# The first cross attention's output product in two parts: three products of 256 columns for four fp32 passes

## The chip, the cores and the metric

One core of a Trainium2 chip (trn2) runs the whole program. The metric is the device time of one launch in microseconds, as the median of the runs; lower is better. A profile of one further execution goes with each kernel. Its engines are named as the profile names them: PE is TensorE's matrix products and PEld its weight loads, DVE is VectorE, ACT ScalarE, POOL GpSimd, SP the sync engine that issues most transfers.

## The reference

The program is a small perceiver: 32 samples of 64 tokens with 256 features, and for each sample 256 context rows. Six stages follow one another, each adding to x:

```
x = x + L0_xattn(layernorm(ctx), layernorm(x))      # the stage that is changed
x = x + L0_attn(layernorm(x));   x = x + L0_ffn(layernorm(x))
x = x + L1_xattn(layernorm(x), ctx, mask)
x = x + L1_attn(layernorm(x));   x = x + L1_ffn(layernorm(x))
```

The first stage, with 16 heads of 64 features:

```
x = layer_norm(x, ln_m_g, ln_m_b);  lat = layer_norm(latents, ln_l_g, ln_l_b)
q = lat @ Wq
kv = concatenate([x, lat], axis=1) @ Wkv;  k, v = split(kv, 2)
dots = einsum('bhid,bhjd->bhij', q, k) * scale       # 64 queries, 256 + 64 keys
attn = softmax(dots)
out = einsum('bhij,bhjd->bhid', attn, v)
return out.reshape(b, m, heads * dim_head) @ Wout    # the product that is changed
```

All inputs and outputs are fp32.

## The kernel before

Each stage is a function with its own block of programs, one for each engine, written out by hand and tied together by semaphores. What an engine does, and in which order, is the order of the calls in its program; no scheduler moves anything. The change is in `cross_attention_0` alone.

The stage walks over steps. A step (`n`) is one sample and four of its heads: two tiles of 128 query rows, `h` = 0 and 1, against 320 keys. There are 128 steps; two steps, for two samples, are a *unit* (`U`, 64 of them), and two units share the weights of their four heads (`kk`, 32 of them). The keys are not projected: the queries are multiplied with Wk first (`begin_qk`, giving `qk`), and the values come from the weighted sums of the context rows (`weigh_rows`, giving `u`) through Wv (`heads_out`, giving `o`) and then through Wout (`add_out`, giving `y`), which DVE adds to `x_sb`.

Eight steps make one *body* (`t` = 0 to 7 in the code, slots t0 to t7 here), four bodies one trip of the loop; the first trip is written out, three more are a loop on each engine. What an engine does in one slot (`slot`):

- PE: transposes the weights of attention of this step (`turn_e`, L324), computes the scores of the next step (`scores`, L336, which in an odd slot waits first for `qk_lo` of the even slot before), then in an even slot `begin_qk` (L360) and `heads_out` (L374), in an odd one a query projection (`project_q`, t1 and t5 only), a transpose of the next group's tile (`turn_hat`, L389), at t3 one of the latents, and `add_out` (L383); last `weigh_rows` (L411, L414), which waits for `e_T_lo`.
- ACT: the high parts of the transposed weights (L477), `u` (L481), two exponentials (L485), then in an even slot the high part of `qk` (L490) and `o` (L495), in an odd one q (L499, t1 and t5), the tile's high parts (L524, L526), the high part of wq (L532, t3 and t7).
- DVE: `e_T_lo`, the low parts of the transposed weights (L124), the two maxima (L586), two normalisations (L590 to L593), then in an even slot the tile's normalisation (L99, L102) and `qk_lo` (L124), and at t0 and t2 something of the latents; in an odd one the tile's low part (L124), the add of `y` to `x_sb` (L647), the statistics of the next tile, at t1 and t3 something of the latents, and at t3 and t7 the low part of wq.
- POOL: the square roots of the normalisations and the low part of the tile's rows.
- SP: the loads of context tiles and of wk, wv, wq and wo, each behind a wait for the last reader of the buffer.

Nearly all products have operands in two parts of a shorter float32 format: `hi` is the rounded value, `lo` the remainder (`remainder`, L122 to L124), and `split_matmul` (L111 to L119) adds hi x hi, hi x lo and lo x hi. `begin_qk`, `heads_out` and `add_out` use plain fp32. `y` and `o` lie in one bank, `yo_ps`.

## Time and profile before

| | us |
|---|---|
| runs | 1928.43, 1933.37, 1933.71 |
| median | 1933.37 |
| profiled execution | 1929.31 |
| its span, first to last instruction | 1927.6 |
| PE busy in the span | 1715.6 (89%) |
| DVE busy in the span | 1260.4 (65%) |
| ACT busy in the span | 847.5 (44%) |

The stage that is changed takes the first 875 us or so. An engine's busy time over the whole span is a mean over stages with different limits, so the rows below are all of this stage. A row of the order of time gives the start of an instruction (or of several of one kind, then with their number), its length, the engine, the line, what is written and what it is written from; a bracket at the end is the time for which the engine stood idle before it, and who ended that. The matrix engine works in a pipeline, so its rows overlap and the distance from start to start tells more than the length.

### The profile page before, as it was taken

To read this page: it belongs to the slowest core of one execution; us is meant where nothing else is said; L and a number is where in the kernel's file an instruction comes from. 1 tells how busy PE (TensorE), PEld (TensorE's weight loads), DVE (VectorE), ACT (ScalarE), POOL (GpSimd) and SP (SyncE) were. 2 spreads that over 40 slices of the span, in tenths; PEclk is the share of its full clock that TensorE was granted. 3 is DMA by queue.
4 is the path that set the end of the run, shared out by engine and by line. 5 is a ranking of instruction groups with operands and counts; after the bars stand their busy time and mean duration, and the time that the engine had idled before them with its cause. 6 is when DMAs were issued, how large, how long until landed. Compare 5 with 4: busy or idle time off the path is not lost. (4 is left out here: it accounts for less than half of the span.)

```text
span 1927.6 us, 36824 instructions
## 1 busy us (share of the span) xinstructions
PE 1715.6 (89%) x12429; PEld 1485.5 (77%) x12430; DVE 1260.4 (65%) x3206; ACT 847.5 (44%) x1949; POOL 535.1 (28%) x615
## 2 busy tenths in 40 slices
PE   4999999999999999996899678899797898737998
PEld 3999999998999899994677568889553455536997
DVE  6888888887888788885466456445344588832332
ACT  3666666665666565662443134443232333402232
POOL 3111111111111111113233363455211555321111
PEclk8999999999999999997899869999898999858999
DMA  4121212221112112222000010000652300192110
GB/s 124 47 62 61 61 59 61 58 58 44 59 57 60 46 53 61 62 61 77 1 0 0 1 45 12 12 23 0 194 175 67 135 1 0 44 335 73 49 53 26
DMA packets 86049, 116.54 MB, mean 60 GB/s; under 512 B 10332, under 2 KB 58503, under 8 KB 85769
## 3 DMA queue, kind: packets, MB, share of 16 engines
q1 hardware_dynamic: 82794, 107.49, 18.1%
q0 software_dynamic: 2384, 6.31, 0.9%
q8 instruction: 87, 1.43, 0.3%
q10 hardware_dynamic: 720, 0.79, 0.2%
q14 instruction: 64, 0.52, 0.1%
HBM read 97.48 MB, written 13.28 MB: 57 GB/s over the span
## 5 line engine op out<-in xcount | busy, mean ns | idle before, releaser
L477 ACT CAST x_e_T_hi<-x_e_T_ps 128x384 fp32r<-128x384 f32 x256 | 110.5, 483 | 230.4 <-PE x_e_T_ps L324 230.4
L108 POOL TENSOR_SCALAR x_rstd<-x_mv 128x1 f32<-128x1 f32 (+1 forms) x71 | 19.4, 273 | 668.4 <-DVE x_mv L84 668.3
L124 DVE TENSOR_TENSOR x_e_T_lo<-x_e_T_ps,x_e_T_hi 128x384 fp32r<-128x384 f32 x256 | 130.9, 552 | 75.2 <-ACT x_e_T_hi L477 74.1
L485 ACT ACTIVATE x_e<-x_s_ps,x_neg_max 128x320 f32<-128x320 f32 x258 | 136.0, 527 | 92.5 <-DVE x_neg_max L586 88.4
L336 PE MATMUL x_s_ps<-x_xn_T_hi,x_qk_hi 128*128 128x320 f32 x516 | 172.9, 335 | 4.0 <-DVE x_qk_lo L124 4.0
L336 PE MATMUL x_s_ps<-x_xn_T_hi,x_qk_lo 128*128 128x320 f32 x516 | 161.9, 314 | 0.0
L336 PE MATMUL x_s_ps<-x_xn_T_lo,x_qk_hi 128*128 128x320 f32 x516 | 161.6, 313 | 0.0
L411 PE MATMUL x_u_ps<-x_e_T_hi,x_xn_hi 128*128 128x256 f32 x512 | 151.0, 317 | 0.0
L586 DVE TENSOR_REDUCE x_neg_max<-x_s_ps 128x1 f32<-128x320 f32 x258 | 125.4, 486 | 23.9 <-PE x_s_ps L336 22.5
L411 PE MATMUL x_u_ps<-x_e_T_hi,x_xn_lo 128*128 128x256 f32 x512 | 132.4, 281 | 0.0
L2632 ACT ACTIVATE m_xT<-m_bank,m_b 128x128 f32 x184 | 49.9, 383 | 158.9 <-PE m_bank L2585 158.9
L324 PE MATMUL x_e_T_ps<-ident,x_p 128*128 128x128 f32 x768 | 106.5, 275 | 8.0 <-issue 8.0
L124 POOL TENSOR_TENSOR m_h_lo<-m_h_raw,m_h_hi 128x1024 fp32r<-128x1024 f32 x32 | 81.4, 2546 | 93.9 <-ACT m_h_hi L1381 93.9
L592 DVE TENSOR_SCALAR x_p<-x_e,x_share 128x320 f32<-128x320 f32 x258 | 100.7, 390 | 9.1
L411 PEld LDWEIGHTS x_u_ps<-x_e_T_hi,x_xn_hi 128*128 128x128 f32 x512 | 96.7, 189 | 12.5 <-issue 10.8
L336 PEld LDWEIGHTS x_s_ps<-x_xn_T_hi,x_qk_hi 128*128 128x128 f32 x516 | 99.3, 192 | 4.4 <-issue 4.4
L411 PE MATMUL x_u_ps<-x_e_T_lo,x_xn_hi 128*128 128x256 f32 x512 | 102.1, 281 | 0.0
L336 PEld LDWEIGHTS x_s_ps<-x_xn_T_lo,x_qk_hi 128*128 128x128 f32 x516 | 99.5, 193 | 0.0
L336 PEld LDWEIGHTS x_s_ps<-x_xn_T_hi,x_qk_lo 128*128 128x128 f32 x516 | 99.0, 192 | 0.0
L411 PEld LDWEIGHTS x_u_ps<-x_e_T_hi,x_xn_lo 128*128 128x128 f32 x512 | 96.9, 189 | 1.6
L2214 POOL TENSOR_TENSOR s_k_diag<-s_qk_T,s_own 128x512 f32<-128x512 f32 x68 | 77.7, 1173 | 62.5 <-PE s_bank L2358 53.9
L324 PEld LDWEIGHTS x_e_T_ps<-ident,x_p 128*128 128x128 f32 x768 | 87.8, 141 | 8.8 <-issue 8.8
(431 smaller groups left out, 4908.1 us busy)
## 6 DMA issues: line engine op xcount, KB each, us to landing
m_w<-L_ffn_W SPq DMA_DIRECT2D x16, 1024.0 KB, 15.1
x_wq_raw<-w SPq DMA_DIRECT2D x34, 256.0 KB, 3.5
x_raw<-ctx SPq DMA_DIRECT2D x66, 128.0 KB, 2.1
x_wv<-w SPq DMA_DIRECT2D x32, 256.0 KB, 3.0
x_wo<-w SPq DMA_DIRECT2D x32, 256.0 KB, 2.7
x_wk<-w SPq DMA_DIRECT2D x32, 256.0 KB, 2.9
x_keys_T<-ctx_T SPq DMA_DIRECT2D x4, 2048.0 KB, 10.0
x_rows<-ctx SPq DMA_DIRECT2D x4, 2048.0 KB, 15.8
```

Of the source, the lines that this page charges most:

```text
L108: step.wait(nc.gpsimd.tensor_scalar(rstd[:, 0:n], mv[:, 0:n, 1], EPS, 1.0, ALU.add, ALU.mult))
L124: return eng.tensor_tensor(lo, x, hi.bitcast(F32), ALU.subtract)
L324: last = nc.tensor.transpose(e_T_ps[:, h, P * c:P * (c + 1)], p[:, h, P * c:P * (c + 1)], ident[:, :])
L336: last = nc.tensor.matmul(s_ps[:, h, 0:ALLK], qk[w_part][:, h, c, m % 2, :], xn_T[k_part][:, g, b, c, :], start=c == at == 0, stop=c == C ...
L411: nc.tensor.matmul(dst, xn[w_part][:, g, b, c, cols], e_T[e_part][:, c, :, :].rearrange("p h n -> p (h n)"), start=at == 0, stop=False)
L477: nc.scalar.copy(e_T[0][:, :, h, :], e_T_ps[:, h, 0:3 * P].rearrange("p (c n) -> p c n", c=3)).then_inc(e_T_hi, 1)
L485: nc.scalar.activation(e[:, h, :], s_ps[:, h, 0:ALLK], ACT.Exp, bias=neg_max[:, h:h + 1], accum_out=total[:, h:h + 1]).then_inc(exp_ready, 1)
L586: nc.vector.tensor_reduce(neg_max[:, h:h + 1], s_ps[:, h, 0:ALLK], X, ALU.max, negate=True).then_inc(max_ready, 1)
L592: nc.vector.tensor_scalar(p[:, h, 0:ALLK], e[:, h, :], share[:, h:h + 1], None, ALU.mult)
L2214: last = nc.gpsimd.tensor_tensor(k_diag[:, j % 2, b, half, :, :], keys.unsqueeze(1).to_broadcast([P, HALF, S]), own[:, :].unsqueeze(2).to_ ...
L2632: last = nc.scalar.activation(h_T[:, bass.ds(j % 2, 1), f, :].rearrange("p h n -> p (h n)"), bank[1 + f // 4][:, P * (f % 4):P * (f % 4 + ...
```

## The change

`add_out` calls `split_matmul` with both operands in two parts. For that, `o_T` becomes a pair: ACT writes the high part where it wrote `o_T` (`store_o`), and DVE writes the remainder right behind `qk_lo` in each even slot (`rest_of_o`). wo becomes a pair, `wo_parts`, once for two units: ACT rounds it at t1 and t5 behind the tile's row copy (`split_wo_hi`), DVE writes the remainder there behind the add of `y`. The high part may be written only when the earlier products are done (`y_mm`) and the last low part is finished (`wo_lo`). SP now loads wo one use ahead, behind `wo_lo` in place of `y_mm`. `add_out` waits for `wo_lo` and `o_lo` where it waited for the load and for ACT.

```diff
-        u_T, o_T = sb("u_T", [P, C, 2, 2, P]), sb("o_T", [P, 2, P])
+        u_T, o_T, wo_parts = sb("u_T", [P, C, 2, 2, P]), parts("o_T", [P, 2, P]), parts("wo_parts", [P, 2, D])
...
-                        if not (begins and half == 0):
-                            passes(y_mm, 2 * (kk + half))
-                            load_w(wo, 3, 2 * jj + half, wo_loaded)
+                        passes(wo_lo, kk + half + 1)
+                        load_w(wo, 3, 2 * jj + half + 1, wo_loaded)
...
                 def add_out(U, half):
                     if half == 0:
-                        pe.wait_ge(wo_loaded, 16 * (U // 2 + 1))
-                    pe.wait_ge(o_sb, U + 1)
+                        pe.wait_ge(wo_lo, U // 2 + 1)
+                    pe.wait_ge(o_lo, U + 1)
                     for pair in range(2):
-                        last = nc.tensor.matmul(y_ps, o_T[:, pair, :], wo[:, pair, :], start=pair == 0, stop=pair == 1)
+                        last = split_matmul(nc, y_ps, [t[:, pair, :] for t in o_T], [t[:, pair, :] for t in wo_parts], pair == 0, pair == 1)
                     last.then_inc(y_mm, 1)
...
                 def store_o(U):
                     act.wait_ge(o_mm, U + 1)
-                    nc.scalar.copy(o_T[:, :, :].rearrange("p r n -> p (r n)"), o_ps).then_inc(o_sb, 1)
+                    nc.scalar.copy(o_T[0][:, :, :].rearrange("p r n -> p (r n)"), o_ps).then_inc(o_sb, 1)
+
+                def split_wo_hi(kk):
+                    act.wait_ge(wo_loaded, 16 * (kk + 1))
+                    if not (isinstance(kk, int) and kk == 0):
+                        act.wait_ge(y_mm, 2 * kk)
+                        act.wait_ge(wo_lo, kk)
+                    nc.scalar.copy(wo_parts[0][:, :, :], wo[:, :, :]).then_inc(wo_hi, 1)
...
+                        if m % 4 == 1:
+                            split_wo_hi(2 * j + t // 4)
...
+                def rest_of_o(U):
+                    dve.wait_ge(o_sb, U + 1)
+                    remainder(nc.vector, o_T[1][:, :, :].rearrange("p r n -> p (r n)"), o_ps, o_T[0][:, :, :].rearrange("p r n -> p (r n)")).then_inc(o_lo, 1)
...
                         rest_of_qk(BODY * LOOP // 2 * gg + m // 2 + 1)
+                        if not (begins and m < 2):
+                            rest_of_o(BODY * LOOP // 2 * gg + m // 2 - 1)
...
                             nc.vector.tensor_tensor(y_tile, y_tile, y_ps, ALU.add).then_inc(y_added, 1)
+                        if m % 4 == 1:
+                            kk = 2 * j + t // 4
+                            dve.wait_ge(wo_hi, kk + 1)
+                            remainder(nc.vector, wo_parts[1][:, :, :], wo[:, :, :], wo_parts[0][:, :, :]).then_inc(wo_lo, 1)
                         tile_stats(i + 1, (at + 1) % 2)
...
+                rest_of_o(UNITS - 1)
                 dve.wait_ge(y_mm, UNITS)
```

On DVE in a slot t1, from the tile's low part to the next slot's `e_T_lo`, the kernel before has:

```order
L124 TENSOR_TENSOR x_xn_T_lo<-x_ab_ps,x_xn_T_hi 128x2x128
L647 TENSOR_TENSOR x_sb<-x_sb,x_yo_ps 128x256
L81 BN_STATS x_stats<-x_raw 128x6
L84 BN_AGGR x_mv<-x_stats 128x2
L91 TENSOR_SCALAR x_x_hat<-x_sb,x_x_mv,x_x_rstd 128x256
L81 BN_STATS x_x_stats<-x_x_hat 128x6
L84 BN_AGGR x_x_mv<-x_x_stats 128x2
L124 TENSOR_TENSOR x_e_T_lo<-x_e_T_ps,x_e_T_hi 128x3x128 x2
```

The changed kernel has the same place as follows, with the low part of wo behind the add:

```order
L124 TENSOR_TENSOR x_xn_T_lo<-x_ab_ps,x_xn_T_hi 128x2x128
L663 TENSOR_TENSOR x_sb<-x_sb,x_yo_ps 128x256
L124 TENSOR_TENSOR x_wo_parts_lo<-x_wo,x_wo_parts_hi 128x512
L81 BN_STATS x_stats<-x_raw 128x6
L84 BN_AGGR x_mv<-x_stats 128x2
L91 TENSOR_SCALAR x_x_hat<-x_sb,x_x_mv,x_x_rstd 128x256
L81 BN_STATS x_x_stats<-x_x_hat 128x6
L84 BN_AGGR x_x_mv<-x_x_stats 128x2
L124 TENSOR_TENSOR x_e_T_lo<-x_e_T_ps,x_e_T_hi 128x3x128 x2
```

So all that DVE does in the rest of the slot stands behind one more instruction. Next DVE at t2, in the kernel before, from `qk_lo` to the maxima of t3:

```order
L124 TENSOR_TENSOR x_qk_lo<-x_ab_ps,x_qk_hi 128x2x8x64
L99 SCALAR_TENSOR_TENSOR x_lat<-x_x_hat,x_x_mv,x_gl 128x256
L102 SCALAR_TENSOR_TENSOR x_lat<-x_lat,x_x_rstd,x_bl 128x256
L124 TENSOR_TENSOR x_e_T_lo<-x_e_T_ps,x_e_T_hi 128x3x128 x2
L586 TENSOR_REDUCE x_neg_max<-x_s_ps 128x1 x2
```

and in the changed one:

```order
L124 TENSOR_TENSOR x_qk_lo<-x_ab_ps,x_qk_hi 128x2x8x64
L124 TENSOR_TENSOR x_o_T_lo<-x_yo_ps,x_o_T_hi 128x256
L99 SCALAR_TENSOR_TENSOR x_lat<-x_x_hat,x_x_mv,x_gl 128x256
L102 SCALAR_TENSOR_TENSOR x_lat<-x_lat,x_x_rstd,x_bl 128x256
L124 TENSOR_TENSOR x_e_T_lo<-x_e_T_ps,x_e_T_hi 128x3x128 x2
L596 TENSOR_REDUCE x_neg_max<-x_s_ps 128x1 x2
```

The low part of o stands behind `qk_lo` and ahead of the latents' normalisation and of `e_T_lo`.

## Rows read from the trace of the kernel before

**Rows 1.** Windows: busy us (instructions) of PE, PEld, DVE, ACT, POOL; clock; DMA; GB/s

```profile
200.00:400.00 200.00, 200.00 (x1749) 191.07 (x1747) 166.09 (x461) 122.85 (x306) 35.98 (x68) 1.00 0.20 59
450.00:460.00 10.00, 6.61 (x51) 5.89 (x52) 3.70 (x12) 3.69 (x9) 1.33 (x3) 0.83 0.02 7
```

**Rows 2.** Order of time (start, length us) on PE, scores of odd slots

```profile
302.52 0.40 PE L336 MATMUL x_s_ps<-x_xn_T_hi,x_qk_hi 128*128 128x320 f32 x1
...
315.99 0.40 PE L336 MATMUL x_s_ps<-x_xn_T_hi,x_qk_hi 128*128 128x320 f32 x1
...
328.25 0.40 PE L336 MATMUL x_s_ps<-x_xn_T_hi,x_qk_hi 128*128 128x320 f32 x1
...
353.72 0.40 PE L336 MATMUL x_s_ps<-x_xn_T_hi,x_qk_hi 128*128 128x320 f32 x1
```

**Rows 3.** Order of time on DVE, t1 to t0 of the next body

```profile
306.89 0.42 DVE L124 TENSOR_TENSOR x_xn_T_lo<-x_ab_ps,x_xn_T_hi 128x256 fp32r<-128x256 f32 x1 [0.40 <-ACT x_xn_T_hi L524]
307.23 0.41 DVE L647 TENSOR_TENSOR x_sb<-x_sb,x_yo_ps 128x256 f32 x1
307.56 0.42 DVE L81 BATCH_NORM_STATS2 x_stats<-x_raw 128x6 f32<-128x256 f32 x1
...
309.84 1.02 DVE L124 TENSOR_TENSOR x_e_T_lo<-x_e_T_ps,x_e_T_hi 128x384 fp32r<-128x384 f32 x2 [0.27 <-ACT x_e_T_hi L477]
...
314.30 1.22 DVE L124 TENSOR_TENSOR x_qk_lo<-x_ab_ps,x_qk_hi 128x1024 fp32r<-128x1024 f32 x1
...
316.46 1.01 DVE L124 TENSOR_TENSOR x_e_T_lo<-x_e_T_ps,x_e_T_hi 128x384 fp32r<-128x384 f32 x2
...
321.56 0.68 DVE L124 TENSOR_TENSOR x_wq_lo<-x_wq_raw,x_wq_hi 128x512 fp32r<-128x512 f32 x1
322.15 1.02 DVE L124 TENSOR_TENSOR x_e_T_lo<-x_e_T_ps,x_e_T_hi 128x384 fp32r<-128x384 f32 x2
...
326.61 1.22 DVE L124 TENSOR_TENSOR x_qk_lo<-x_ab_ps,x_qk_hi 128x1024 fp32r<-128x1024 f32 x1
...
335.57 1.02 DVE L124 TENSOR_TENSOR x_e_T_lo<-x_e_T_ps,x_e_T_hi 128x384 fp32r<-128x384 f32 x2 [1.53 <-ACT x_e_T_hi L477]
...
342.19 1.02 DVE L124 TENSOR_TENSOR x_e_T_lo<-x_e_T_ps,x_e_T_hi 128x384 fp32r<-128x384 f32 x2 [0.94 <-ACT x_e_T_hi L477]
...
352.03 1.22 DVE L124 TENSOR_TENSOR x_qk_lo<-x_ab_ps,x_qk_hi 128x1024 fp32r<-128x1024 f32 x1
```

**Rows 4.** Order of time on PE, t1: output product and the matmuls behind

```profile
306.01 1.03 PE L383 MATMUL x_yo_ps<-x_wo,x_o_T 128*128 128x256 f32 x4
...
307.00 0.28 PE L411 MATMUL x_u_ps<-x_e_T_hi,x_xn_lo 128*128 128x256 f32 x1
307.12 0.28 PE L411 MATMUL x_u_ps<-x_e_T_hi,x_xn_hi 128*128 128x256 f32 x1
```

**Rows 5.** Order of time on PEld, t1: weight loads of the query product

```profile
304.49 0.19 PEld L119 LDWEIGHTS x_ab_ps<-x_xn_T_hi,x_wq_lo 128*128 128x128 f32 x1
304.60 0.19 PEld L116 LDWEIGHTS x_ab_ps<-x_xn_T_hi,x_wq_hi 128*128 128x128 f32 x1
```

**Rows 6.** Order of time on ACT, t1 and t3

```profile
306.49 0.37 ACT L524 CAST x_xn_T_hi<-x_ab_ps 128x256 fp32r<-128x256 f32 x1
306.74 0.42 ACT L526 CAST x_xn_hi<-x_hat 128x256 fp32r<-128x256 f32 x1
...
319.60 0.43 ACT L526 CAST x_xn_hi<-x_hat 128x256 fp32r<-128x256 f32 x1
319.90 0.64 ACT L532 CAST x_wq_hi<-x_wq_raw 128x512 fp32r<-128x512 f32 x1
```

**Rows 7.** Order of time on DVE, first slot of the stage

```profile
46.03 1.22 DVE L124 TENSOR_TENSOR x_qk_lo<-x_ab_ps,x_qk_hi 128x1024 fp32r<-128x1024 f32 x1
```

**Rows 8.** Order of time on PE, the scores behind it

```profile
47.40 0.39 PE L336 MATMUL x_s_ps<-x_xn_T_hi,x_qk_hi 128*128 128x320 f32 x1 [1.54 <-DVE x_qk_lo L124]
```

**Rows 9.** Page, part 6, loads of wo: count, KB, us to landing

```profile
x_wo<-w SPq DMA_DIRECT2D x32, 256.0 KB, 2.7
```

More of the change, by code:

```diff
@@ L221, in cross_attention_0 @@
         e_T_mm, e_T_hi, e_T_lo, u_mm, u_sb, o_mm, o_sb, y_mm, y_added = (sem(n) for n in ("e_T_mm", "e_T_hi_sb", "e_T_lo_sb", "u_mm", "u_sb", "o_mm", "o_sb", "y_mm", "y_added"))
+        o_lo, wo_hi, wo_lo = sem("o_lo_sb"), sem("wo_hi"), sem("wo_lo")
         dve_step, pool_step = sem("dve_step"), sem("pool_step")
@@ L315, in _ @@
                 sp.wait_ge(wk_loaded, 16 * (1 + loads))
+                sp.wait_ge(wo_loaded, 16 * (1 + loads))
                 sp.wait_ge(moved, 64 * (STEPS // BODY))
```

## Prediction

> **What bounds the kernel now.** The change lies in one of the kernel's six stages, the first cross attention, so I read that stage alone. First its windows: in 200 us of it TensorE is busy for all 200 us, at the granted clock 1.00 (2.4 GHz), VectorE for 166 us, ScalarE for 123 us [rows 1]. So TensorE sets the pace, and what is taken off it is taken off the run as long as nothing else is late. Next the order of time, engine by engine, over one body of eight slots, t0 to t7, 51.2 us long (353.72 - 302.52, the scores of one t1 to those of the next [rows 2]); there are 16 bodies. An even slot computes scores, a query-key product and a value product; an odd slot computes scores, transposes a tile and adds one output product. The rows are of the body whose t1 begins at about 302 us.
>
> What the reader is to see there is that VectorE's 83% is not even. Before e_T_lo, its first work of a slot, it waits 1.53 us at t6 and 0.94 us at t7, 0.27 us at t2, and at t3 and t4 not at all [rows 3]: from t2 to the end of t4 VectorE is a second engine without room. And it has a deadline there: the scores of each odd slot wait for qk_lo of the slot before.
>
> **What TensorE gains.** From the first record of the product to the second matmul behind it is 307.00 - 306.01 = 0.99 us; less the 0.12 us by which the next 256-column product of two parts follows, 0.87 us are the product's [rows 4]. The new one is six matmuls of that kind: 6 x 0.12 = 0.72 us. The gain is 0.15 us a product, 0.6 us a body; for 64 products 9.6 us, if nothing else is late.
>
> The new product loads weights six times, 0.19 us each. In the query product, which has this form already, such loads start 0.11 us apart and overlap [rows 5], so I keep 0.72. Did they not overlap, the product would take 6 x 0.19 = 1.14 us, 0.27 us more than now; that is a rival below. The Trainium skill, "Perfetto Trace Analysis", section Identifying the Most-Contended Engine, would have TensorE judged by the busy share of its weight loads rather than of its matmuls, which speaks for that rival; the rows speak against it.
>
> **What VectorE and ScalarE take on.** Each price by the nearest row:
> - wo's high part on ScalarE: 0.64 us, as wq's of the same shape [rows 6]. It stands in t1 and t5 behind the tile's row copy, which starts at 306.74; the instruction behind such a copy follows 319.90 - 319.60 = 0.30 us after it. So it can run from 307.04 to 307.68. It also waits for the product of its own slot: six matmuls from 306.01, the last begun at 306.61 and 0.28 us long, so 306.89. Behind it ScalarE waits for the next slot's transposes (as VectorE then waits for ScalarE, [rows 3]), so it costs ScalarE nothing.
> - wo's low part on VectorE: the next instruction follows 322.15 - 321.56 = 0.59 us behind its start, as with wq's [rows 3]. VectorE is ready for it at 307.56 and must wait for ScalarE's 307.68. The hand-over costs 0.03 us (the tile's high part ends at 306.49 + 0.37 = 306.86, its low part begins at 306.89 [rows 3, 6]), so it starts at 307.71 and the slot's rest begins at 308.30 instead of 307.56: 0.74 us late. Bounds: 0.59 us with no wait; and 1.01 us if the product counts as done only at the end of its present record, 306.01 + 1.03 = 307.04, and each hand-over costs 0.15 us (307.19, copy to 307.83, start at 307.98). 0.15 us is what TensorE took in the one place where it stood for VectorE: qk_lo ended at 46.03 + 1.22 = 47.25, the scores began at 47.40 [rows 7, 8]. I take 0.74, since rows of these two engines in this slot give it.
> - o's low part on VectorE, in every even slot right behind qk_lo: as the tile's low part, 256 columns out of the same kind of memory, 307.23 - 306.89 = 0.34 us [rows 3]. It is wanted by the product most of a slot later, so only its length counts.
> - o's high part on ScalarE is the copy that stood there before. The load of wo is issued one use ahead, behind wo's low part; it lands 2.7 us after its issue [rows 9] and is wanted four slots later. On the sync queue the wait in t1 and t5 is passed about 0.7 us later than before; behind it stands the load of a tile that waits for t2 or t6 anyway. Nothing.
> - The loop's code on TensorE is 64 matmuls longer. At a jump back TensorE idles some 3.4 us (10.00 less 6.61) [rows 1]; were that to grow with the code, by a few per cent, it would be 0.1 us each time. Nothing.
>
> **The chain, t1 to t5.** From the start of e_T_lo to the start of qk_lo it is 314.30 - 309.84 = 4.46 us at t2 and 326.61 - 322.15 = 4.46 us at t4, so a late start is handed on whole [rows 3].
> - t2: 0.74 less the 0.27 us that VectorE idled: e_T_lo is 0.47 us late. qk_lo ends at 314.30 + 0.47 + 1.22 = 315.99; the scores of t3 can start 0.15 us later, at 316.14. They started at 315.99 [rows 2], and TensorE, 0.15 us ahead by the product of t1, could be there at 315.84. It waits 0.30 us.
> - Behind qk_lo come o's low part, 0.34 us, then the latents' normalisation, then e_T_lo of t3, at 316.46 + 0.81. From there to e_T_lo of t4 it is 5.69 us without a wait, so that one too is 0.81 us late.
> - t4: qk_lo ends at 326.61 + 0.81 + 1.22 = 328.64, and the scores of t5 start at 328.79 instead of 328.25 [rows 2]: 0.54 us later than before. What TensorE saved at t1 and t3 is gone, and more.
> - From t5 on VectorE has room again: it idled 1.53 us before t6, where now 0.74 come in t5, and 0.94 us before t7, where 0.34 come in t6. So the products of t5 and t7 are true gains, 2 x 0.15 = 0.30 us. What is late next is qk_lo of t0: at its former 352.03 + 1.22 + 0.15 = 353.40 [rows 3] it still comes before the scores of the next t1, which could move from 353.72 to 353.57. No wait, with 0.17 us to spare.
>
> A body: +0.54 - 0.30 = +0.24 us. 16 bodies: +3.8 us. At the stage's end o's low part, 0.42 us and a hand-over of 0.03, stands ahead of the last product: 0.45 - 0.15 = +0.3 us. Sum: +4.1 us. TensorE computes 9.6 us less and waits some 13 us more.
>
> The sum was made against the profiled execution, 1929.3 us (its span is 1927.6). The three timed runs go from 1928.4 to 1933.7 with the median at 1933.4, so that execution stands at their low end; I add to the middle between the two, 1931.3: **1935.4 us**. A change of less than 0.3% (5.8 us) can't be told from none here.
>
> **Rivals.**
> - VectorE keeps up. If t2 to t4 had some 0.7 us more room than the rows say, the scores would never wait, and the run would gain the 9.6 us: 1921.7 us. For it: VectorE is busy for only 83% of the stage. Against it: no wait before e_T_lo at t3 and t4, so there is nothing to take.
> - wo's split is one chain through three engines, and VectorE stands in it. By the upper bound above t1 is 1.01 instead of 0.74 us late; each body loses 0.27 us more, 0.51 us, and the run 16 x 0.51 + 0.3 = 8.5 us: 1939.8 us, slower than before. It decides from 0.36 us a body on. For it: the hand-over to TensorE did take 0.15 us. Against it: that from ScalarE to VectorE doesn't.
> - The waits cost TensorE its clock. At the loop's jump back, with 3.4 us idle in 10, the mean clock was 0.83 [rows 1], which is 1.7 us of full speed. Once a body that is 16 x 1.7 = 27 us: with the 4.1 us, 1962 us. Against it: the two waits of a body are 0.3 and 0.7 us.
> - The change doesn't do what it says: the weight loads set the split product's pace, and 64 x 0.27 = 17 us are lost: 1948.6 us. Against it: the 0.12 us between such matmuls all through this stage.
>
> **How the numbers follow.** Forecast 0.54, VectorE keeps up 0.11, the chain through three engines 0.30, clock 0.02, weight loads 0.03. The forecast's own range is 1930 to 1939. The range of 1926 to 1943 takes in the chain and half of the way to the first rival; that rival and the two dear ones, 0.16, are left out. Faster 0.12: the first rival and a little of the forecast. Slower 0.33: the last three, less what of the chain stays under 0.36 us a body, and the upper end of the forecast. Same 0.55.
>
> **What would show it.** In the profile after: six matmuls a product, in about 0.72 us; waits of TensorE on x_qk_lo in every body, some 0.3 us at t3 and 0.7 us at t5, and none at t1 and t7; no idle time of VectorE before e_T_lo at t2; wo's low part starting 0.15 us behind the point at which VectorE was ready. A body should take 51.4 us instead of 51.2. Wrong would be no wait of TensorE on x_qk_lo (then the first rival), waits at all four odd slots, or a wait of TensorE for o's or wo's low part.

## The result, and the profile after

Five runs of the changed kernel have their median at 1920.18 us (1915.89 to 1920.69), five of the kernel before at 1930.18 us. The ratio is 0.9948, with a 95% interval of 0.9932 to 0.9964: 10 us faster. The forecast was 1935.4 us with a range of 1926 to 1943; the time lies outside the range, on the side that was given a chance of 0.12.

The head of the profile page after, its span and the first line of its part 1 (busy time, share of the span, instructions):

```profile
span 1917.6 us, 37301 instructions
...
PE 1706.8 (89%) x12557; PEld 1476.3 (77%) x12558; DVE 1297.7 (68%) x3302; ACT 852.3 (44%) x1981; POOL 534.2 (28%) x615
```

TensorE is busy 8.8 us less and VectorE 37 us more than the 1715.6 and 1260.4 us before. Where the 10 us come from is read from the starts of the scores, slot by slot, in both traces. From the first t1 of the stage to its last scores it is 866.35 - 47.40 = 818.95 us before and 855.95 - 47.36 = 808.59 after: 10.4 us, so the whole difference lies in this stage. It falls into four parts (lengths of bodies from the scores of one t1 to those of the next; there are fifteen such lengths, 0 to 14, and a last piece from the sixteenth t1 to the stage's last scores):

| part of the stage | before | after | difference, us |
|---|---|---|---|
| body 0 and the end | | | +0.2 |
| bodies 1 to 3, in the written-out trip | 51.21 each | 50.53 each | -2.0 |
| nine looped bodies without a jump | 51.20 each | 51.18 each | -0.1 |
| two looped bodies with the jump back | 57.47, 57.58 | 53.35, 53.33 | -8.4 |

The forecast was +0.24 us for each of 16 bodies, and nothing for the jump. So two things need a cause: the jump back, which nothing in the change seems to touch, and the written-out trip, which behaves otherwise than the loop.

**The jump.** Order of time on TensorE of the kernel before (start, length, in brackets the idle time ahead and what ended it), behind the first jump back:

```profile
450.50 0.33 PE L324 MATMUL x_e_T_ps<-ident,x_p 128*128 128x128 f32 x1 [1.39 <-issue]
453.72 0.97 PE L324 MATMUL x_e_T_ps<-ident,x_p 128*128 128x128 f32 x5 [2.89 <-issue]
```

The same place of the kernel after, at its two jumps, and its window there beside that of [rows 1] (core time, busy us of PE, PEld, DVE, ACT, POOL, granted clock, DMA):

```profile
448.85 0.87 PE L325 MATMUL x_e_T_ps<-ident,x_p 128*128 128x128 f32 x6 [1.85 <-issue]
...
655.19 0.87 PE L325 MATMUL x_e_T_ps<-ident,x_p 128*128 128x128 f32 x6 [1.33 <-issue]
```

```profile
447.00:457.00 10.00, 8.15 (x78) 7.56 (x78) 6.81 (x19) 4.61 (x12) 1.70 (x3) 1.00 0.08 19
```

Before, TensorE waits twice for "issue", that is for nothing the profile shows: 1.39 us, then one transpose, then 2.89 us. In the 10 us from 450 us its granted clock was 0.83 [rows 1], between its two levels of 1.2 and 2.4 GHz. After, it waits once, for 1.85 us, and the clock stays at 1.00. A jump costs 57.47 - 51.20 = 6.3 us before and 53.35 - 51.18 = 2.2 us after. Of the 6.3 us the two waits are 4.28; a clock of 0.83 over 10 us is, as an estimate, another 1.7 us of full speed.

**The looped body.** Scores of t1, t3, t5 and the next t1 after, which answer to [rows 2]:

```profile
300.52 0.40 PE L337 MATMUL x_s_ps<-x_xn_T_hi,x_qk_hi 128*128 128x320 f32 x1
...
313.89 0.41 PE L337 MATMUL x_s_ps<-x_xn_T_hi,x_qk_hi 128*128 128x320 f32 x1
...
326.54 0.42 PE L337 MATMUL x_s_ps<-x_xn_T_hi,x_qk_hi 128*128 128x320 f32 x1 [0.33 <-DVE x_qk_lo L124]
...
351.70 0.40 PE L337 MATMUL x_s_ps<-x_xn_T_hi,x_qk_hi 128*128 128x320 f32 x1
```

The body takes 351.70 - 300.52 = 51.18 us. Shifted by the 2.00 us by which this body begins earlier, t5 starts at 328.54 where it stood at 328.25: 0.29 us later than before, and the wait on x_qk_lo is there. The rest of the chain on VectorE, which answers to [rows 3]:

```profile
305.24 0.41 DVE L663 TENSOR_TENSOR x_sb<-x_sb,x_yo_ps 128x256 f32 x1
305.72 0.69 DVE L124 TENSOR_TENSOR x_wo_parts_lo<-x_wo,x_wo_parts_hi 128x512 fp32r<-128x512 f32 x1
306.33 0.42 DVE L81 BATCH_NORM_STATS2 x_stats<-x_raw 128x6 f32<-128x256 f32 x1
...
308.19 0.99 DVE L124 TENSOR_TENSOR x_e_T_lo<-x_e_T_ps,x_e_T_hi 128x384 fp32r<-128x384 f32 x2
...
313.75 0.42 DVE L124 TENSOR_TENSOR x_o_T_lo<-x_yo_ps,x_o_T_hi 128x256 fp32r<-128x256 f32 x1
...
315.11 1.02 DVE L124 TENSOR_TENSOR x_e_T_lo<-x_e_T_ps,x_e_T_hi 128x384 fp32r<-128x384 f32 x2
...
325.26 1.22 DVE L124 TENSOR_TENSOR x_qk_lo<-x_ab_ps,x_qk_hi 128x1024 fp32r<-128x1024 f32 x1
```

e_T_lo has lost its idle time at t2 and is 308.19 + 2.00 - 309.84 = 0.35 us late, at t3 0.65 us; qk_lo of t4 ends at 326.48, and the scores begin 0.06 us behind it. The product itself, which answers to [rows 4]:

```profile
303.94 0.36 PE L116 MATMUL x_yo_ps<-x_wo_parts_hi,x_o_T_hi 128*128 128x256 f32 x1
304.14 0.28 PE L117 MATMUL x_yo_ps<-x_wo_parts_lo,x_o_T_hi 128*128 128x256 f32 x1
...
304.62 0.28 PE L119 MATMUL x_yo_ps<-x_wo_parts_hi,x_o_T_lo 128*128 128x256 f32 x1
304.74 0.28 PE L412 MATMUL x_u_ps<-x_e_T_hi,x_xn_hi 128*128 128x256 f32 x1
```

From the second on its six matmuls are followed by the next one after 0.12 us, the first after 0.20; slots with a product and no wait are 0.14 to 0.20 us shorter.

**The written-out trip.** There bodies 1 to 3 are 0.68 us shorter and no wait of TensorE on x_qk_lo is found. VectorE in t1 and t2 of such a body, before and after:

```profile
104.16 0.18 DVE L84 BATCH_NORM_AGGREGATE x_x_mv<-x_x_stats 128x2 f32<-128x6 f32 x1
105.01 1.02 DVE L124 TENSOR_TENSOR x_e_T_lo<-x_e_T_ps,x_e_T_hi 128x384 fp32r<-128x384 f32 x2 [0.67 <-ACT x_e_T_hi L477]
```

```profile
104.96 0.18 DVE L84 BATCH_NORM_AGGREGATE x_x_mv<-x_x_stats 128x2 f32<-128x6 f32 x1
105.06 0.99 DVE L124 TENSOR_TENSOR x_e_T_lo<-x_e_T_ps,x_e_T_hi 128x384 fp32r<-128x384 f32 x2
```

Before, VectorE idles 0.67 us ahead of e_T_lo at t2, where in the looped body of [rows 3] it was 0.27. After, wo's low part fits into that time: e_T_lo starts where it did. The rows also show what an idle time in brackets is worth: where nothing is waited for, e_T_lo follows the start of the aggregation by 0.10 us, not by its 0.18, so the room was 0.75 us here, and 0.35 in the looped body.

### The profile page after: what moved, and what is told of

It is laid out like the page before. It is cut to its first block and busy times, and to the rows that moved or that the text cites. A ratio compares the mean times of both kernels' runs of the same rounds, so it can differ in the third digit from the quotient of the medians.

```text
span 1917.6 us, 37301 instructions
## 1 busy us (share of the span) xinstructions
PE 1706.8 (89%) x12557; PEld 1476.3 (77%) x12558; DVE 1297.7 (68%) x3302; ACT 852.3 (44%) x1981; POOL 534.2 (28%) x615
## 3 DMA queue, kind: packets, MB, share of 16 engines
q8 instruction: 87, 1.43, 0.3%
## 5 line engine op out<-in xcount | busy, mean ns | idle before, releaser
L412 PE MATMUL x_u_ps<-x_e_T_hi,x_xn_hi 128*128 128x256 f32 x512 | 139.1, 294 | 0.0
L596 DVE TENSOR_REDUCE x_neg_max<-x_s_ps 128x1 f32<-128x320 f32 x258 | 120.9, 485 | 14.4 <-PE x_s_ps L337 13.0
L602 DVE TENSOR_SCALAR x_p<-x_e,x_share 128x320 f32<-128x320 f32 x258 | 104.8, 406 | 9.1
L2606 PEld LDWEIGHTS m_bank<-m_x_T,x_sb 128*128 128x128 f32 x736 | 87.3, 195 | 4.6 <-issue 2.6
```

The lines of the kernel that those rows point to most:

```text
L412: nc.tensor.matmul(dst, xn[w_part][:, g, b, c, cols], e_T[e_part][:, c, :, :].rearrange("p h n -> p (h n)"), start=at == 0, stop=False)
L596: nc.vector.tensor_reduce(neg_max[:, h:h + 1], s_ps[:, h, 0:ALLK], X, ALU.max, negate=True).then_inc(max_ready, 1)
L602: nc.vector.tensor_scalar(p[:, h, 0:ALLK], e[:, h, :], share[:, h:h + 1], None, ALU.mult)
L2606: last = nc.tensor.matmul(bank[1 + f // 4][:, P * (f % 4):P * (f % 4 + 1)], w1_now[:, par, c, P * f:P * (f + 1)], x_T[:, c, :], start=c == ...
```

## The experiments

**Theories.** Theory 1 has two halves. Each product gains 0.17 us, and in the loop alone VectorE's deadline from t2 to t4 takes it back; and the jump's shorter wait has nothing to do with the product, it comes from where TensorE's code lies: the change puts 60 more instructions ahead of the loop and 64 into it. The rivals: the jump is shorter because TensorE is held back by VectorE there (A), or the product's gain is simply what is measured (B), or the loop's own length and content set the jump (C).

In the times below a thing must be known: between the stage's last scores and the end of the span the traces take from 1051 to 1062 us, in kernels that differ nowhere there. So two runs can be some us apart for that alone, and each verdict on the stage is read from the trace, from the scores of its first t1 to its last scores:

| kernel | stage in the trace, us | median, us | ratio to before |
|---|---|---|---|
| before | 818.95 | 1927.8 to 1930.2 | 1 |
| changed | 808.59 | 1920.2 | 0.9948 [0.9932, 0.9964] |
| changed, no low parts | 800.49 | 1906.1 | 0.9885 [0.9870, 0.9899] |
| before, low parts alone | 821.15 | 1925.6 | 0.9997 [0.9985, 1.0009] |
| before, 1 more ahead | 818.63 | 1927.9 | 1.0001 [0.9990, 1.0012] |
| before, 4 more | 810.42 | 1920.6 | 0.9958 [0.9943, 0.9972] |
| before, 8 more | 811.02 | 1916.5 | 0.9948 [0.9931, 0.9965] |
| before, 60 more | 812.03 | 1919.2 | 0.9953 [0.9940, 0.9967] |
| before, 64 more | 811.04 | 1918.6 | 0.9951 [0.9936, 0.9965] |
| before, 128 more | 810.58 | 1924.0 | 0.9979 [0.9966, 0.9992] |
| before, 240 more | 817.23 | 1947.7 | 1.0103 [1.0085, 1.0122] |
| before, 256 more | 818.77 | 1954.2 | 1.0128 [1.0104, 1.0153] |
| changed, 4 more | 809.05 | 1917.1 | 0.9941 [0.9926, 0.9956] |
| changed, 132 more | 808.67 | 1922.2 | 0.9967 [0.9953, 0.9980] |
| changed, 196 more | 818.26 | 1943.0 | 1.0077 [1.0056, 1.0097] |
| changed, wo's low part on GpSimd | 814.42 | 1919.8 | 0.9966 [0.9952, 0.9980] |
| changed, written out | 796.37 | 1904.4 | 0.9874 [0.9857, 0.9891] |
| before, written out | 806.43 | 1909.9 | 0.9915 [0.9899, 0.9930] |

The short instructions of the placing runs take time themselves where there are many: with 60 or 64 the first t1 begins at 47.1 and 46.9 us (47.4 before), with 128 at 52.8, with 256 at 72.6. That is why the totals of the last rows are high; the stage column is free of it.

**Without the low parts.**

```
-  last = split_matmul(nc, y_ps, [t[:, pair, :] for t in o_T], [t[:, pair, :] for t in wo_parts], ...)
+  last = split_matmul(nc, y_ps, [o_T[0][:, pair, :]] * 2, [wo_parts[0][:, pair, :]] * 2, ...)
-  rest_of_o(BODY * LOOP // 2 * gg + m // 2 - 1)
-  remainder(nc.vector, wo_parts[1][:, :, :], wo[:, :, :], wo_parts[0][:, :, :]).then_inc(wo_lo, 1)
```

> The changed kernel without the low parts: VectorE computes no remainder of o or wo, and the product's six matmuls read the high parts in their place (so the output product is that of the high parts alone). TensorE's code is as long, and lies where it does, in the changed kernel. Theory 1 (VectorE's deadline from t2 to t4 costs each looped body what the product gains, and the jump back of the loop became shorter for another reason, where the code lies): every body is 0.70 to 0.76 us shorter than before, in the loop too, no wait of TensorE on x_qk_lo at t3 and t5, the jump's slots as in the changed kernel (7.3, 6.7 us); 1930.2 - 16 x 0.73 - 8.3 = about 1910 us. Rival A (the jump is shorter because TensorE is held back by VectorE there): the jump's slots are as in the kernel before (10.2, 8.1 us), about 1918 us. Rival B (VectorE keeps up anyway): nothing to gain beyond the changed kernel, 1920 us.

This kernel leaves out both remainders, and its waits for them become waits for the high parts. As all three matmuls of a split product then read the high parts, it adds hi x hi three times, and not once as the expectation has it: its output product is another, and what it shows is the time alone.

Measured: looped bodies of 50.53 us, as in the written-out trip, 0.68 us less than before (a little under the 0.70 to 0.76 expected); jumps as in the changed kernel. Waits of TensorE from 100 to 830 us (us in total, times, longest):

```profile
PE x_e_T_ps L325 <- issue: 2.9, 2, 1.5
PE x_s_ps L337 <- DVE x_qk_lo L124: 0.8, 2, 0.5
```

In the changed kernel each of the twelve looped bodies has a wait on x_qk_lo at t5; here two waits are left, each in a slot behind a jump. So it is VectorE's added work that costs the looped bodies the product's gain, and rivals A and B fall: VectorE does not hold anything back here, and the jump is short all the same.

**The low parts alone.**

```
+  def rest_of_o(U):
+      dve.wait_ge(o_sb, U + 1)
+      remainder(nc.vector, spare_o[...], o_ps, o_T[...]).then_inc(o_lo, 1)
+  remainder(nc.vector, spare_wo[:, :], k["ones"][:, :], k["ones"][:, :])
-  pe.wait_ge(o_sb, U + 1)
+  pe.wait_ge(o_lo, U + 1)
```

> The kernel before, with VectorE's added work alone: a remainder of 256 columns behind qk_lo in every even slot (the product waits for it), and one of 512 columns in t1 and t5, both into spare tiles; the product stays at four fp32 passes. TensorE's code has its old length and place. Theory 1: the scores of t3 and t5 wait for x_qk_lo as in the changed kernel, a looped body takes 0.15 to 0.4 us more than before, the written-out bodies nothing; the jump's slots as before (10.2, 8.1 us); 1930.2 + 12 x 0.15 to 0.4 = 1932 to 1935 us. Rival A (VectorE's work shortens the jump): the jump's slots become 7.3 and 6.7 us, about 1925 us.

Measured: looped bodies of 51.36 to 51.40 us, 0.18 more than before; the written-out bodies 51.21, no more; the stage 2.2 us longer. The total, 0.9997, can't show 2 us. Waits from 100 to 830 us:

```profile
PE x_e_T_ps L326 <- issue: 7.9, 4, 2.6
...
PEld x_s_ps L338 <- DVE x_qk_lo L124: 2.0, 11, 0.2
```

The scores of t5 wait (those of t3, where a wait was expected too, do not; wo's remainder reads constants here and does not wait for ScalarE), and the jump is as dear as before, with its four waits at two jumps. That is the first half of theory 1 from the other side, and against rival A once more.

**The loop's code moved, by 60 and by 4 instructions.**

```
+  for _ in range(60):          # the other kernel: 4
+      pe.sem_inc(passed, 1)
```

> The kernel before, with 60 more short instructions in TensorE's stream ahead of the stage, so that the loop's first instruction lies as deep in the stream as in the changed kernel; the loop itself is untouched. Theory 1 (where the loop's code lies sets the wait behind the jump): one wait behind each jump back instead of two, of 1.3 to 1.9 us, and no fall of the granted clock there; the bodies as before; 1930.2 - 8.3 + the time of the 60 instructions = about 1922 us. Rival C (the loop's own length and content, or how far TensorE's queue is ahead, set it): two waits behind each jump, of 1.1 to 1.4 and 2.6 to 2.9 us, as before; about 1930 us.

> As the run with 60, with 4 instructions. Theory 1 with a fine grain (a few instructions decide): the waits behind the jump change, to one, or by over 0.5 us. Theory 1 with a coarse grain: two waits of 1.1 to 1.4 and 2.6 to 2.9 us, within some 0.2 us of before; about 1930 us. Rival C: as before too, so this run tells only the grain, and that only if the run with 60 shows one wait.

Measured: both lose the second wait. Behind the first jump, with 60 and with 4:

```profile
450.72 0.87 PE L324 MATMUL x_e_T_ps<-ident,x_p 128*128 128x128 f32 x6 [1.96 <-issue]
```

```profile
450.27 0.87 PE L324 MATMUL x_e_T_ps<-ident,x_p 128*128 128x128 f32 x6 [1.51 <-issue]
```

All other bodies keep their 51.2 us. One point missed its expectation: with 60, the first jump still cost 54.89 - 51.21 = 3.7 us, as the granted clock fell behind its single wait (0.67 from 452 to 457 us, an estimated 1.7 us of full speed); why it fell there and behind no other single wait of this length stays open. The second jump cost 2.0 us, and with 4 instructions both did. The kernel before, with four instructions that compute nothing, is as fast as the changed one. Rival C falls (the loop is untouched), and the grain is fine.

**Which places are bad? Steps of 8, 64 and 128, and a single instruction.**

> The changed kernel with 4 more short instructions in TensorE's stream ahead of the stage, nothing else. The kernel before lost its second wait behind the jump back when the loop moved by 4 and by 60 instructions, so the place counts by a few instructions. If the place alone decides, and counts in steps of 8 instructions (the loop began at 3781 with two waits, at 3785 and 3841 with one; here at 3845, which in steps of 8 stands as 3781 does): two waits behind each jump, 1.1 to 1.4 and 2.5 to 2.9 us, the granted clock falls, about 1920 + 8 = 1928 us, no gain left over the kernel before. If the one place of before is bad for another reason (a larger step, or that place with that loop's length): one wait of 1.3 to 1.9 us, 1920 us.

> The kernel before with 8 short instructions more in TensorE's stream ahead of the stage (the loop begins at 3789). By steps of 8: two waits behind each jump as at 3781, about 1928 us. By a larger step: one wait as at 3785, about 1919.5 us.

> The kernel before with 128 short instructions more in TensorE's stream ahead of the stage: the loop begins at 3909, which stands to steps of 128 instructions as 3781 does. If the bad place repeats every 128 instructions (or a divisor of it that the other runs have not excluded): two waits behind each jump back, 1.1 to 1.4 and 2.5 to 2.9 us, about 1928 us. If not: one wait of 1.1 to 2.0 us, about 1920 us.

> The same with 64: the loop begins at 3845, as in the changed kernel with 4 more, but has the length of before. If the place of the loop's first instruction alone decides: one wait, as that run had, about 1920 us. If the bad place repeats every 64 instructions and the changed kernel with 4 more escaped it by its loop's 64 more instructions: two waits, about 1928 us.

> The same with 1 (the loop begins at 3782), for the grain. If single instructions decide: one wait, about 1920 us. If steps of 2 or 4 do: two waits, 1928 us.

Measured: one wait each, of 1.15 to 2.08 us, with 4 more in the changed kernel and with 8, 64 and 128 more in the one before. So steps of 8, of 64 and of 128 instructions are all wrong. With a single one more, the jump stays as dear but its two waits become one:

```profile
452.77 1.37 PE L324 MATMUL x_e_T_ps<-ident,x_p 128*128 128x128 f32 x6 [4.17 <-issue]
...
663.99 0.98 PE L324 MATMUL x_e_T_ps<-ident,x_p 128*128 128x128 f32 x6 [4.70 <-issue]
```

That row told the rule. The 4.17 us are about the 1.39 and 2.89 of before together: the code has moved by one instruction, and the transpose that could run between the two waits no longer can. Its weight load still ran, as the rows of PEld with one more show:

```profile
449.86 0.14 PEld L324 LDWEIGHTS x_e_T_ps<-ident,x_p 128*128 128x128 f32 x1 [1.47 <-issue]
452.77 0.33 PEld L324 LDWEIGHTS x_e_T_ps<-ident,x_p 128*128 128x128 f32 x2 [2.77 <-issue]
```

So a border lies in the code there, at one fixed place, and what stands behind it comes later. Numbered through TensorE's program (a count of the program, which no view shows), the jump goes to instruction 3782; the first transpose is the weight load 3784 and the matmul 3785, and it ran; shifted by one, its weight load is 3785 and ran, its matmul is 3786 and did not. The border is in front of 3786. The page of the kernel before has a row of instruction packets (packets, MB, share), which gives their size, 1.43 MB / 87 = 16 KB:

```profile
q8 instruction: 87, 1.43, 0.3%
```

Around the first jump of the kernel before two of them start, at 447.7 and 451.0 us, and take 1.2 and 1.4 us; TensorE goes on 1.6 and 1.4 us behind their ends, at 450.50 and 453.72. Where the jump is cheap there are two as well, with 4 more at 447.4 and 450.9 us; but there TensorE, which went on at 450.27, does not stand still for the second. The Trainium skill, "Runtime: NRT & Kernel Launch", section Instruction fetch mechanics, says that an engine's code is refilled in blocks of 16 KiB, 256 instructions, and that a taken branch to a target outside what is held must fetch that block first. The packets, by their size and times, and the waits agree; that a block holds 256 instructions is what the next runs test.

**The rule tested.** The rule: blocks of 256 instructions with borders in front of 3786 and every 256 from there. A jump is dear when its target lies a few instructions ahead of a border, for it then waits for two blocks one after the other.

> The kernel before with 256 short instructions more in TensorE's stream ahead of the stage, so the loop stands to blocks of 256 as before: the jump's target 4 instructions ahead of a border. Rule of blocks of 256: two waits behind each jump, about 1.3 and 2.8 us, the second behind one transpose of x_e_T_ps; about 1928 us. If the period is not a divisor of 256: one wait of 1.1 to 2.1 us, 1920 us.

> The changed kernel with 196 short instructions more ahead of the stage: its loop's target, 4038, then stands 4 ahead of a border by the rule. Rule of blocks: two waits behind each jump as in the kernel before, the second behind one transpose, each jump some 4 us dearer; 1920 + 8 = about 1928 us, and the change is then worth 0.1% or nothing. If the changed kernel's loop escapes for another reason (its length): one wait, 1920 us.

> The kernel before with 240 more: by the rule the border lies 20 instructions behind the jump's target, between the second and the third matmul of the scores. Rule of blocks: one wait of 1.1 to 2.1 us before x_e_T_ps, then six transposes and two matmuls of the scores without a wait, then a second wait before the third matmul of the scores (x_s_ps), shorter than 2.8 us by the time of what ran, about 2 us; about 1926 us. Without the rule: one wait before x_e_T_ps and none in the scores, 1920 us.

> The changed kernel with 132 more: the loop's last instruction stands to blocks of 256 as in the kernel before (192 of 256), its target does not (68 instructions ahead of a border). Rule of blocks with the target: one wait of 1.1 to 2.1 us before x_e_T_ps, what is left of a second one is hidden behind 68 instructions or under 1 us; about 1920 us. If it is the loop's end that decides: two waits, 1928 us.

Measured: the waits of all four are those of the rule (the totals are not those expected, as the added instructions take time ahead of the stage). With 256 more, the old waits are back, 1.59 and 2.89 us, the second again behind one transpose. The changed kernel with 196 more, its target 4 instructions ahead of a border:

```profile
464.46 0.32 PE L325 MATMUL x_e_T_ps<-ident,x_p 128*128 128x128 f32 x1 [1.88 <-issue]
467.43 1.32 PE L325 MATMUL x_e_T_ps<-ident,x_p 128*128 128x128 f32 x5 [2.65 <-issue]
```

Its stage takes 818.26 us, 0.7 less than that of the kernel before: at a place as bad, the change is worth next to nothing. (The written-out bodies still give their 2.0 us, but these two jumps, at 58.25 and 58.01 us, were together 1.2 us dearer than those of the kernel before.) With 132 more, 68 instructions ahead of a border, it keeps one wait and 808.67 us, though the loop's end stands to the borders as in the kernel before; so it isn't the end that decides. The sharpest is the border 20 instructions behind the target, where the rule names the instruction that waits. The kernel before with 240 more:

```profile
473.20 0.87 PE L324 MATMUL x_e_T_ps<-ident,x_p 128*128 128x128 f32 x6 [1.33 <-issue]
473.83 0.39 PE L336 MATMUL x_s_ps<-x_xn_T_hi,x_qk_hi 128*128 128x320 f32 x1
474.06 0.31 PE L336 MATMUL x_s_ps<-x_xn_T_lo,x_qk_hi 128*128 128x320 f32 x1
476.44 0.56 PE L336 MATMUL x_s_ps<-x_xn_T_hi,x_qk_lo 128*128 128x320 f32 x1 [2.06 <-issue]
```

Six transposes and two matmuls run, and the third matmul of the scores waits, 2.06 us: nothing that it reads is late, only its code.

**wo's low part on GpSimd.**

```
-  dve.wait_ge(wo_hi, kk + 1)
-  remainder(nc.vector, wo_parts[1][:, :, :], wo[:, :, :], wo_parts[0][:, :, :]).then_inc(wo_lo, 1)
+  passes(wo_hi, kk + 1)
+  remainder(nc.gpsimd, wo_parts[1][:, :, :], wo[:, :, :], wo_parts[0][:, :, :]).then_inc(wo_lo, 1)
```

> The changed kernel with wo's low part on GpSimd, behind the rows' low part of t1 and t5, and not on VectorE. If VectorE's lateness from t2 to t4 is what eats the product's gain in the loop: VectorE gets 0.6 to 0.7 us back at t1; o's low part, 0.34 us in t2, stays, so e_T_lo of t3 and t4 is 0.34 us late and not 0.65, the scores of t5 start where they did before the change (326.6 + 0.34 + 1.22 + 0.06 = 328.2 on before's clock), and a looped body is 0.02 + 2 x 0.17 = 0.36 us shorter: 51.18 - 0.36 = 50.8 us, 12 x 0.36 = 4.3 us, 1920 - 4.3 = about 1916 us. Rival: GpSimd's own work is late with it (x_rstd is wanted by VectorE in each even slot), or VectorE and GpSimd slow each other: bodies of 51.2 us or more, 1920 us or more. TensorE's code is that of the changed kernel, so the jump's slots stay.

Measured: the rival. Looped bodies of 51.6 to 51.8 us, half a microsecond more than in the changed kernel; the written-out ones keep their 50.5. Order of time on GpSimd, then on VectorE, in t2 and t6:

```profile
309.11 1.27 POOL L124 TENSOR_TENSOR x_wo_parts_lo<-x_wo,x_wo_parts_hi 128x512 fp32r<-128x512 f32 x1
...
335.57 1.27 POOL L124 TENSOR_TENSOR x_lat_rows<-x_twice,x_lat_rows 64x512 fp32r<-64x512 f32 x1 [0.43 <-POOL x_wo_parts_lo L124]
```

```profile
309.71 0.85 DVE L602 TENSOR_SCALAR x_p<-x_e,x_share 128x320 f32<-128x320 f32 x1
...
335.69 1.33 DVE L602 TENSOR_SCALAR x_p<-x_e,x_share 128x320 f32<-128x320 f32 x1
```

VectorE's x_p takes 0.39 us as a rule; here it ends at 310.56 and 337.02, 0.18 us behind the ends of GpSimd's work at 310.38 and 336.84. It is so throughout: from 60 to 830 us, 26 of 238 such x_p take more than 0.6 us, and each of them runs beside one of these two GpSimd operations and ends 0.18 or 0.19 us behind it; the others take at most 0.39 us. VectorE's e_T_lo keeps its 0.55 us beside the same operations. So the second half of the rival is what happened: this operation of VectorE was held up while GpSimd worked. Of the 0.6 us taken off VectorE at t1, 0.46 came back in t2, so t5 waits as long as before; and GpSimd's later x_lat_rows lengthened the slot ahead of t7 by 0.5. The Trainium skill, "SBUF — State Buffer", section SBUF: two separate sides, says that VectorE, in some kinds of operation, and GpSimd share a pair of ports that one of them holds for a whole instruction while the other is blocked; these rows agree.

**Both kernels written out.**

```
-  for m in range(BODY * LOOP):
-      slot(0, m)
-  with pe.Fori(1, STEPS // (BODY * LOOP)) as gg:
+  for gg in range(STEPS // (BODY * LOOP)):
       for m in range(BODY * LOOP):
           slot(gg, m)
```

(and the same on the other engines)

> The changed kernel with the four trips of the first cross attention written out on every engine, no loop: no jump back, and no wait that compares a register in this stage. If the looped body's lost gain comes from VectorE's dearer waits in the loop (a dependent step costs 0.11 us more there: 0.63 us from line 99 to line 102 where the written-out trip takes 0.52) then every body is 50.53 us, as the written-out bodies of the changed kernel are: 12 x 0.65 = 7.8 us less, and 2.1 us less for each of two jumps, so about 1920 - 12 = 1908 us. If the first trip's bodies are shorter for another reason (they stand at the start): bodies of 51.2 us and only the jumps gone, 1916 us. If fetching four times the code holds TensorE up: waits on issue all along the stage, 1920 us or more.

> The kernel before with the four trips of the first cross attention written out on every engine, so that neither the jump back nor the loop's dearer waits stand in the comparison. What the jump costs is then gone: bodies of 51.2 us all along, 2 x 6.3 = 12.5 us less in the stage, about 1928 - 12.5 = 1915.5 us. Against it the changed kernel written out has 16 bodies of 50.53 us: the change's own worth is 16 x 0.67 = 10.7 us, and the measured times should stand about 11 us apart (1904.4 was measured there). If written-out bodies of the kernel before were shorter too (VectorE's cheaper waits gave TensorE something there as well), bodies under 51.1 us and less than 11 us between the two.

Measured: the changed kernel written out has fourteen bodies of 50.5 us behind the first, so the shorter bodies are not a matter of standing at the start, and the trace lists no wait of PE from 60 to 830 us; its stage is 12.2 us shorter, and it runs in 1904.4 us, faster than both kernels. The kernel before, written out, has 51.2 us throughout: the jumps were all that its loop cost, 12.5 us. Between the two stages there are 806.43 - 796.37 = 10.1 us, the change's own worth where VectorE has the room (16 x 0.67 = 10.7 were expected); between the medians only 5.5, within what the rest of the run scatters. VectorE's step from line 99 to line 102, in the changed kernel's loop and written out:

```profile
311.58 0.48 DVE L99 SCALAR_TENSOR_TENSOR x_hat<-x_raw,x_mv,x_gm 128x256 f32<-128x256 f32 x1
312.21 0.49 DVE L102 SCALAR_TENSOR_TENSOR x_hat<-x_hat,x_rstd,x_bm 128x256 f32<-128x256 f32 x1 [0.15 <-DVE x_hat L99]
```

```profile
309.95 0.48 DVE L99 SCALAR_TENSOR_TENSOR x_hat<-x_raw,x_mv,x_gm 128x256 f32<-128x256 f32 x1
310.46 0.48 DVE L102 SCALAR_TENSOR_TENSOR x_hat<-x_hat,x_rstd,x_bm 128x256 f32<-128x256 f32 x1
```

0.63 us in the loop, 0.51 without it. Such dependent steps are what gives the written-out body its 0.40 us more room at t2: in the kernel before, from the start of x_stats to that of x_x_mv, it is 1.83 us in the looped body and 1.43 in the written-out one. That they are dearer in the loop is shown; that it is because their waits there compare with a register, as the code does, is argued and was not tried by itself.

## Why the prediction was wrong

- **The jump back.** This step failed, and it is most of the miss. The prediction took some 3.4 us of idle time at a jump from the window of [rows 1], which begins within the first wait (the two together are 4.28 us), asked whether it would grow with the code's length, and put "Nothing". The waits depend not on how long the code is but on where it lies: the 60 instructions added ahead of the loop moved its target from 4 ahead of a block's border to 200 ahead of one, and 8.4 us went. It is luck, neither the product's doing nor lasting: at a bad place the changed kernel's stage takes 818.26 us. The step should have said that the price of a jump could move both ways, by as much as the 2.89 us that its second wait showed and the clock behind it.
- **One body for sixteen.** This step failed too. The rows were of one looped body and the sum multiplied it by 16. Four bodies are written out, and there VectorE had 0.67 us ahead of e_T_lo at t2 where the looped one had 0.27. The rival "VectorE keeps up" was turned down for want of 0.7 us more room; in the written-out trip 0.4 was enough, and bodies 1 to 3 went its way, 0.68 us shorter each. That the measured time is near its 1921.7 us is chance: it was to come from 16 bodies.
- **The chain in a looped body.** The mechanism was there: TensorE waits on x_qk_lo at t5 in all twelve looped bodies and at t3 loses 0.09 us, t1 and t7 keep their gain, the idle time ahead of e_T_lo at t2 is gone, and the lateness is handed on to t4. The sizes were off, most to the dear side. wo's low part cost 0.76 us where 0.74 were said, with the 0.15 us wait for ScalarE as reckoned; but the room at t2 was 0.35 us rather than the 0.27 in the bracket, since e_T_lo starts before the aggregation's record ends, and the steps ahead of it shrank by another 0.06, so e_T_lo was 0.35 and not 0.47 us late. The release of the scores took 0.06 us, not the 0.15 of [rows 7, 8]. On the way from there to t4 o's low part added 0.30 us where 0.34 were said, and the scores of t5 moved by +0.29 and not +0.54. From there to the next t1 it is 351.70 - 326.54 = 25.16 us after and 353.72 - 328.25 = 25.47 before [rows 2], 0.31 less where 0.30 were said. A body: 0.29 - 0.31 = -0.02 us where +0.24 stood.
- **The product and its weight loads.** The matmuls follow by 0.12 us, as the query product's rows said, but for the first at 0.20, so a product takes 0.80 us and not 0.72; the gain came out at 0.17 us each ((51.21 - 50.53) / 4) where 0.15 were said. The dear rival of the weight loads did not happen, nor did the clock's.
- **The stage's end.** The wait for o's low part grew from 0.47 to 0.93 us, 0.46 where 0.45 were said.

## What to carry to other kernels

Before costing a change inside a loop, read a body of each kind of code the stage has, looped and written out: the same instructions had 0.35 us of room in one and 0.75 in the other, and that decided whether the change gained 0.68 us a body or nothing. Where the trace shows TensorE waiting on "issue" behind a jump, treat that time as a die that any added instruction rolls again: compare two versions with their loops at the same place to a block of 256 instructions, or written out, or else the place is measured and not the change. And if the code may be long, write the loop out: here that took 12.5 us off the stage of the kernel before, and the change 10.4.

## What the runs showed of the hardware

- A jump back of TensorE cost 2.0 to 2.5 us at most places, with one wait of 1.1 to 2.1 us; 5.9 to 7.1 us when its target stood 3 or 4 instructions ahead of a border that comes every 256 instructions, with 3.7 to 4.7 us of waits; and 5.4 to 5.5 us with the border 20 instructions behind the target. Behind the dear jumps the granted clock fell (0.54 from 662 to 667 us in the kernel before), and once behind a single wait of 1.96 us (3.7 us for that jump).
- At each jump two instruction packets of 16 KB came one after the other, 3.0 to 4.0 us apart, and where TensorE waited for one it went on 1.3 to 1.6 us behind its end.
- VectorE's step from line 99 to line 102, the second dependent on the first, took 0.63 us in a looped trip and 0.51 in a written-out one.
- VectorE's x_p, 0.39 us long, took up to 1.34 us beside a GpSimd operation of 1.27 us; its e_T_lo did not slow there.
- The rest of the run, unchanged, scattered between 1051 and 1062 us in the traces, as much as the change itself made in this stage.
